# Attention over 32 head pairs: another order of VectorE's maxima, bank copies and division

## What was changed

VectorE drains a chunk's job ahead of the chunk's third round. The last rounds are dealt anew: chunk 6 has rounds 12, 13 and 14, chunk 7 round 15 alone. The middle round of a job stands one part (keys) or two parts (values) later. In chunk 3 VectorE only copies the row sums from PSUM to `Otn`; the reciprocal is taken in chunk 7, between the negated maximum and the drain, and the multiplication follows the drain. The copy of the next output waits until the multiplication is done.

```diff
-        o_sb, l_ps, rl_ready, ot_ready = sem("o_sb"), sem("l_ps"), sem("rl_ready"), sem("ot_ready")
+        o_sb, l_ps, l_sb, rl_ready, ot_ready = sem("o_sb"), sem("l_ps"), sem("l_sb"), sem("rl_ready"), sem("ot_ready")
...
-        ROUNDS = [(None, None, None), (0, 1, 2), (3, 4, 5), (6, 7, None), (8, 9, None), (10, 11, None), (12, 13, None), (14, 15, None)]
+        ROUNDS = [(None, None, None), (0, 1, 2), (3, 4, 5), (6, 7, None), (8, 9, None), (10, 11, None), (12, 13, 14), (15, None, None)]
...
-                    if i == 5:
+                    if i == 6:
                         middle()
...
-                        if k == 1 and i == 2:
+                        if k == 1 and i == 4:
                             middle()
...
                     if s == 3:
-                        pe.wait_ge(rl_ready, p + 1)
+                        pe.wait_ge(l_sb, p + 1)
...
+            def copy_l(pair):
+                dve.wait_ge(l_ps, pair + 1)
+                dve.tensor_copy(Otn[:, :], psL).then_inc(l_sb, 1)
+
+            def invert_l(pair):
+                dve.wait_ge(l_sb, pair + 1)
+                dve.reciprocal(Otn[:, :], Otn[:, :]).then_inc(rl_ready, 1)
+
             def divide(pair):
 
-                dve.wait_ge(l_ps, pair + 1)
-                dve.reciprocal(Otn[:, :], psL).then_inc(rl_ready, 1)
                 dve.wait_ge(rl_ready, pair + 1)
...
                     if s == 0:
                         dve.wait_ge(pv_done, T + 2)
+                        dve.wait_ge(ot_ready, p + 1)
                         copy_o()
...
                     if s == 3:
-                        divide(p)
+                        copy_l(p)
                     if more:
-                        for n in ROUNDS[s]:
+                        for n in ROUNDS[s][0:2]:
                             if n is not None:
                                 chunk_max(p + 1, n)
                         if s == NC - 1:
                             negate_max(p + 1)
+                    if s == NC - 1:
+                        invert_l(p)
                     if has_job(t, final):
                         drain(it, JOBS[t], [low_bank(t), psB])
+                    if s == NC - 1:
+                        divide(p)
+                    if more and ROUNDS[s][2] is not None:
+                        chunk_max(p + 1, ROUNDS[s][2])
...
             add_rows(nb, PAIRS)
+            copy_l(PAIRS)
+            invert_l(PAIRS)
             divide(PAIRS)
```

## The computation

```python
# x (4, 256, 256), context (4, 4096, 192), 16 heads of 64
q = layernorm(x) @ Wq; k = context @ Wk; v = context @ Wv      # split into heads
attn = softmax(q @ k.T * 64 ** -0.5)                           # 256 x 4096 for each head
x = x + (attn @ v) @ Wo + bo
```

## Baseline

| quantity | before |
|---|---|
| median of the runs | 2436.61 us |
| profiled execution, its own time | 2446.03 us |
| profiled execution, span | 2444.2 us |
| mean granted TensorE clock | 0.971 |
| PE busy | 2123.3 us (87%) |
| VectorE busy | 1533.0 us (63%) |
| ScalarE busy | 1319.2 us (54%) |
| GpSimd busy | 1423.7 us (58%) |

### Its profile

How to read it: one execution, slowest core, us unless ns; L and a number is a source line. 1 busy time by engine, 2 the same in 40 slices (tenths; PEclk the granted TensorE clock), 3 DMA queues, 4 the chain that set the end, 5 groups by cost and what they waited for, 6 DMA issues and landing times. The chain is left out here.

```text
span 2444.2 us, 51608 instructions
## 1 busy us (share of the span) xinstructions
PE 2123.3 (87%) x19834; PEld 1550.4 (63%) x19834; DVE 1533.0 (63%) x1727; ACT 1319.2 (54%) x1593; POOL 1423.7 (58%) x652
## 2 busy tenths in 40 slices
PE   4799999998999999989899989999989868666998
PEld 3567666766676766666666666766666643223777
DVE  5666666666666666656565666666656515996575
ACT  2466666665656566656566666665656642001341
POOL 0366666666666666666666666666666660553364
PEclk9999999999999999999999999999999988997999
DMA  7000001120000012010001020000010002000230
GB/s 214 20 26 13 25 13 38 30 50 13 25 13 25 20 30 55 25 26 12 25 12 26 25 55 25 25 12 25 12 25 3 6 1 115 0 0 9 83 117 35
DMA packets 44681, 80.08 MB, mean 33 GB/s; under 512 B 7072, under 2 KB 31264, under 8 KB 43696
## 3 DMA queue, kind: packets, MB, share of 16 engines
q1 hardware_dynamic: 44464, 76.80, 11.1%
HBM read 70.03 MB, written 5.31 MB: 31 GB/s over the span
## 5 line engine op out<-in xcount | busy, mean ns | idle before, releaser
L746 POOL TENSOR_TENSOR acc<-acc,PR 128x1024 f32<-128x1024 f32 x480 | 1148.8, 2393 | 528.4 <-ACT PR L542 507.4
L617 DVE TENSOR_REDUCE amx<-ps 128x2 f32<-128x1024 f32 x512 | 627.3, 1225 | 555.1 <-PE ps L317 554.7
L542 ACT ACTIVATE PR<-ps 128x1024 f32<-128x1024 f32 x512 | 518.9, 1019 | 193.6 <-PE ps L325 193.5
L502 ACT ACTIVATE ps<-NM 128x1024 f32<-128x1024 f32 x416 | 427.2, 1028 | 334.3 <-DVE V L602 215.0
L333 PE MATMUL ps<-PR,V 128*64 128x256 f32 x4096 | 514.8, 395 | 0.1
L325 PE MATMUL ps<-qh,KH 64*128 64x256 f32 x2048 | 327.4, 313 | 79.9 <-ACT ps L502 76.7
L333 PEld LDWEIGHTS ps<-PR,V 128*64 128x64 f32 x4096 | 278.2, 140 | 165.7 <-issue 36.3
L325 PEld LDWEIGHTS ps<-qh,KH 64*128 64x128 f32 x2048 | 199.7, 188 | 198.7 <-ACT ps L502 137.3
L300 PE MATMUL ps<-wv,C 64*128 64x256 f32 x4608 | 321.4, 282 | 1.5 <-DVE x L645 0.7
L300 PEld LDWEIGHTS ps<-wv,C 64*128 64x128 f32 x4608 | 306.6, 187 | 18.6 <-issue 7.4
L289 PE MATMUL ps<-C,wk 64*128 64x512 f32 x2304 | 316.0, 400 | 1.5 <-DVE x L645 1.4
(11 more groups left out here) (167 smaller groups left out, 1865.1 us busy)
## 6 DMA issues: line engine op xcount, KB each, us to landing
wk<-wk_split SPq DMA_DIRECT2D x62, 192.0 KB, 3.2
wv<-wv_split SPq DMA_DIRECT2D x30, 384.0 KB, 5.1
bc<-wm_rows SPq DMA_DIRECT2D x16, 512.0 KB, 4.9
craw<-in_ctx SPq DMA_DIRECT2D x30, 256.0 KB, 3.9
we<-in_we SPq DMA_DIRECT2D x8, 768.0 KB, 7.0
wo<-in_wo SPq DMA_DIRECT2D x68, 64.0 KB, 2.2
wq<-in_wq SPq DMA_DIRECT2D x32, 128.0 KB, 2.7
craw<-in_ctx SPq DMA_DIRECT2D x30, 128.0 KB, 3.9
```

Source lines behind the costliest of these rows:

```text
L502: act.activation(ps[:, first_bank:first_bank + 2, :].rearrange("p h (k n) -> p h k n", k=2), row.unsqueeze(2).to_broadcast([P, 2, 2, ROWS] ...
L542: act.activation(PR[:, pr_slot(t, hf), :, :, :].rearrange("p h k n -> p (h k n)"), ps[:, bank:bank + 2, :].rearrange("p h n -> p (h n)"), ...
L617: dve.tensor_reduce(amx[:, :, t, c], psG, AX.X, ALU.max).then_inc(g_max, 1)
L746: pool.tensor_tensor(flat(acc[:, :, :, :]), flat(acc[:, :, :, :]), flat(PR[:, pr_slot(t, hf), :, :, :]), ALU.add).then_inc(acc_done, 1)
```

## Measured

The edit saved 6.3% of the run time.

The changed kernel takes 2284.23 us (median of 4 runs, 2279.82 to 2295.47) against 2439.31 us for the kernel before in the same comparison: a ratio of 0.9369, 95% interval 0.9328 to 0.9410, 155 us less. The forecast was 2340 us, 2308 to 2390: the direction was right, and the gain was half as large again as the 99 us that were forecast.

What follows compares the result with a forecast made beforehand. TensorE was taken to bound the attention. From 2436.6 us, 134 us of removed waits came off and 32 us for the division at the pair's end went on: 2335, stated as 2340 us, range 2308 to 2390.

Steps and rivals of the forecast that it cites:

- the late drain: Chunks 1 and 2: draining after the third maximum delays ScalarE's seeds; TensorE's scores wait 1.10 and 0.67 us, nearly all removable.
- the reciprocal and the multiplication, 1.75 and 2.53 us: Chunk 3: both stand ahead of VectorE's first maximum, so TensorE's middle round waits 2.07 us; moving them removes nearly all.
- The later middle round costs little: Moving a job's middle round later was said to cost little; the sum gave it no term.
- The division's move, 69 us less 32: Division from chunk 3 to 7: frees chunk 3's middle-round wait, 2.15 us a pair, for 1 us charged at the pair's end.
- The way to a slower kernel: Pair's end: division exposed whole, 4.7 us a pair, 150 us, outweighs the 134 us; about 2453 us; chance of slower 0.08.

## Afterwards

### Why the prediction was too small

**The main cause of the outcome.** The kernel became 155 us faster mainly because VectorE now drains a chunk's job before it reduces the third round: with that alone the kernel took 2334.96 us instead of 2443.01, 108 us less. With everything changed but the drain's place and the deal of the rounds it took 2363.53 us, and 2284.87 with the drain moved as well: 68 us by the ratios (some 14 to either side), 79 by the plain times, the largest part from that side too. Standing the middle round later in the job gave 21 us alone, and moving the division out of chunk 3 gave 34 us on top of the rest (2318.60 us without it). The new deal of the rounds gave nothing (2284.87 us with the old one against 2284.23). The ratios fit together: drain 0.9559 times middle round 0.9929 is 0.9491, against 0.9496 for the kernel with everything but the division's move.

**Chunks 1 and 2, the late drain: right in kind, too small in size. This is the first step that failed.** The forecast gave the earlier drain TensorE's waits for ScalarE's seeds ahead of the scores, 40.9 us over 20 pairs, 65 us in all. Those of chunks 2 and 3 went: with the drain moved alone, the waits for seeds fell from 76.7 to 19.2 us over the whole execution, by 57.5. But the drain brought 108 us. Most of the rest lies in chunk 3, where it cut a second wait that the forecast had given wholly to the division's place: TensorE's waits for the maximum that frees its middle round fell from 81.1 to 57.6 us, by 23.5, while the division still stood in front of that maximum.

**Chunk 3, "the reciprocal and the multiplication, 1.75 and 2.53 us": the second duration was not the multiplication's own.** The forecast took both as the operations' price, in chunk 3 and at the pair's end. Alone the multiplication takes 0.42 us. It took 2.53 us because it began 0.14 us after a 2.4 us addition of GpSimd on tiles in SBUF, and it ended 0.28 us after that addition had. With that one addition left out of the kernel before, it took 0.43 us and the whole kernel 70 us less (2380.11 against 2449.96). An earlier drain starts the addition earlier relative to the division, and the multiplication then waits for its rest only (0.6 to 1.0 us in all). The Trainium skill states this in "SBUF — State Buffer", section "Who interferes with whom": a VectorE operation with two inputs in SBUF and a GpSimd operation that reads SBUF lock each other out for the whole instruction, and whichever issues first has the port. The traces agree: with the division in chunk 3, every multiplication that met an addition ended 0.28 to 0.29 us after it, whether it took 0.6 or 2.5 us, and a reciprocal, with one input, took 1.74 to 1.76 us beside an addition and without one. The trace of the kernel before told as much: the multiplication's durations ran from 424 to 2539 ns, with a median of 2533.

**The clock, which the sum left out.** In the kernel before, the wait in chunk 3 was followed by a fall of TensorE's granted clock in 13 of 30 pairs. Stretches of one of them (us from start to end, us, busy time and count of PE, PEld, DVE, ACT, POOL, then the granted clock as a share of full speed):

```profile
1077.00:1079.00 2.00, 0.00 (x0) 0.00 (x0) 2.00 (x2) 0.53 (x1) 1.92 (x2) 1.00 0.00 0
1079.00:1080.00 1.00, 0.88 (x4) 0.79 (x6) 0.11 (x2) 0.00 (x0) 1.00 (x1) 0.55 0.00 0
1080.00:1082.00 2.00, 2.00 (x16) 1.72 (x16) 1.32 (x2) 0.76 (x2) 0.14 (x1) 0.50 0.03 8
1082.00:1083.00 1.00, 1.00 (x12) 0.62 (x10) 1.00 (x2) 0.73 (x2) 0.00 (x0) 0.74 0.29 28
1083.00:1085.00 2.00, 2.00 (x24) 1.31 (x22) 0.16 (x1) 1.56 (x2) 0.28 (x1) 1.00 0.58 183
```

TensorE stood idle, and when it went on it had half its clock, 1.2 of 2.4 GHz, until about 1082.5. Such a stretch counts as busy. From the start of chunk 2's weighted sum to that of chunk 3's it took 9.7 to 9.8 us without a fall and 10.0 to 11.2 with one; with the next chunk taken in, the mean is 16.18 us without and 17.63 with, so a fall cost about 1.45 us, an estimated 19 us for the 13. With the drain moved alone one such fall was left, an estimated 17 us less; in the changed kernel none was. Added up, the 57.5 us of the seeds, the 23.5 us of the second wait and these 17 us make 98 us of the 108 measured for the drain; some 10 us are not traced.

**"The later middle round costs little": wrong in sign. The second step that failed.** The forecast put the middle round's later place in the job at nothing. It gained 21 us alone (2422.35 against 2443.01). It takes off a stall in which the round waited for the previous maximum; the trace had it as a round of 0.50 us instead of 0.40, not as idle time, and the forecast read idle time alone. Part of the 21 us may be the clock's: with the middle round moved alone it fell behind chunk 3's wait in 6 pairs instead of 13, which at 1.45 us each is an estimated 10 us. No run parts the two.

**The division's move, 69 us less 32: the right total from wrong terms, by luck.** The forecast had it free TensorE's whole wait for the middle round in chunk 3, 2.15 us a pair, and charged 1 us at the pair's end, 37 us in all. It measured 34 us. But beside the moved drain it frees only 1.28 us a pair in chunk 3 and costs only 0.43 at the pair's end: TensorE has the weighted sum, the row maximum and the query's projection in between, and waits 9.6 us in all for the division. The way to a slower kernel, a division exposed whole at 4.7 us a pair, did not come about; even with the rounds dealt as before the wait there was 16.3 us in all.

**What stays open.** Why the clock falls after some of the 2 us waits and not after others was not tried. Nor were the 108 us of the drain divided by a run of their own: the parts of 57.5, 23.5 and 17 us are read from the traces. The kernel with everything changed but the drain's place and the deal, where the drain is worth 68 to 79 us, supports only that some 30 to 40 of the 108 belong to the division's wait and the falls of the clock behind it, with which 23.5 and 17 us agree.

### What to carry to other kernels

Before a duration is used as an operation's price, look at the spread of that operation in the trace: here a median at six times the minimum was a wait recorded as work, and its cause was what another engine did at its start. A wait of TensorE cost more than its idle time where the clock fell behind it, and a stall inside a stream of matmuls showed only as a longer matmul. Where two parts of a change shorten the same wait, their gains do not add (the drain: 108 us alone, 68 to 79 us last); each is to be tried alone and beside the other.

### What the runs showed of the hardware that was not expected

- A VectorE multiplication of two tiles in SBUF, 0.42 us alone, took up to 2.54 us when it started just behind a GpSimd addition, and its record shows the wait as busy time; it ended 0.28 us after the addition.
- TensorE's granted clock fell to half behind a wait of no more than 2.2 us, in 13 of 30 pairs and not in the others, and each fall cost about 1.45 us more.
